# Decoder layer on one core: GpSimd's gathers of the expert stage each wait for the gather two places ahead

### What does this kernel compute?

```python
x = x + attention(layernorm(x), ...)          # 16 heads of 128, weights as 4-bit codes times scales
x = x + routed_by_token_id(layernorm(x), ...) # 4 gated MLPs, one per range of token ids
x = x + ffn(layernorm(x), ...)
# ffn, over T = 1024 tokens of width 256:
scores = sigmoid(xs @ router_w.T)             # 32 experts
_, idx = top_k(scores + bias, 4)
w = scores[idx] / (scores[idx].sum() + 1e-20)
out = sum over experts of (silu(xs @ wg) * (xs @ wu)) @ wd * combine[:, expert]
out = out + shared_mlp(xs)
```

### What was edited?

Two gathers of a set may be under way at once. Before a row, residual or result gather is issued, GpSimd waits for the semaphore of the gather two places earlier in the same set. The one semaphore of the residual gathers becomes two, taken in turn, and every engine that waited for all eight now waits for both. The earlier waits all stay.

```diff
+FLIGHT = 2
...
-        d_x2, d_xt = sem("d_x2"), sem("d_xt")
+        d_x2, d_xt = sem("d_x2"), [sem(f"d_xt{v}") for v in range(FLIGHT)]
...
             for n in range(ROWS):
                 wait(pool, t_x, n - min(STEPS, 4 + n // 6) + 1)
+                if n >= FLIGHT:
+                    pool.wait_ge(d_g[(n - FLIGHT) % STEPS], ((n - FLIGHT) // STEPS + 1) * 16)
                 pool.indirect_dma_start(out=xg[:, n % STEPS, :], out_offset=None, in_=h_dram,
...
             for t in range(NT):
                 pool.wait_ge(t_gu, SH + ROWS - STEPS - 2 + t)
+                wait(pool, d_xt[t % FLIGHT], t // FLIGHT * 16)
                 pool.indirect_dma_start(out=x_all[:, t, :], out_offset=None, in_=x2_dram,
-                                        in_offset=bass.IndirectOffsetOnAxis(ap=dest[:, t:t + 1], axis=0)).then_inc(d_xt, 16)
+                                        in_offset=bass.IndirectOffsetOnAxis(ap=dest[:, t:t + 1], axis=0)).then_inc(d_xt[t % FLIGHT], 16)
...
-            pool.wait_ge(d_xt, 16 * NT)
+            for v in range(FLIGHT):
+                pool.wait_ge(d_xt[v], 16 * NT // FLIGHT)
...
                 pool.wait_ge(y_done, needed[k])
+                if n >= FLIGHT:
+                    t_old, k_old = gather_order[n - FLIGHT]
+                    pool.wait_ge(d_yg[t_old][place_of(k_old)], 32 if k_old == 1 else 16)
                 apart(pool)
```

More of the change, by code:

```diff
@@ L1464, in _ @@
                 if k == TOPK - 1:
-                    pe.wait_ge(d_xt, 16 * NT)
+                    for v in range(FLIGHT):
+                        pe.wait_ge(d_xt[v], 16 * NT // FLIGHT)
                     pe.matmul(into, ident[:, :], x_acc[:, t, :], start=False, stop=True, skip_group_check=True).then_inc(t_cmb, 1)
@@ L2182, in _ @@
                 if j == USED - len(diag_order):
-                    dve.wait_ge(d_xt, 16 * NT)
+                    for v in range(FLIGHT):
+                        dve.wait_ge(d_xt[v], 16 * NT // FLIGHT)
                 if j + 3 < USED:
```

### Where does the old version spend its time?

The page is one execution under the profiler, slowest core; times in us unless marked ns, Lnnn a source line. Parts: engine busy times, 40 slices in busy tenths (PEclk is TensorE's granted clock), DMA queues, the critical chain, the costliest instruction groups (busy, mean ns, idle before and its releaser), DMA issues.

```text
span 519.8 us, 11360 instructions
## 1 busy us (share of the span) xinstructions
PE 486.8 (94%) x3222; PEld 431.2 (83%) x3222; DVE 384.7 (74%) x977; ACT 288.2 (55%) x804; POOL 201.9 (39%) x248
## 2 busy tenths in 40 slices
PE   6999999999999999999999999889987998999786
PEld 6789999999999998998998989689766566877575
DVE  5689978878878879879879888686866653344456
ACT  2667666667657666667657665565335455522222
POOL 4418613404404405305214216327045656365550
PEclk9999999999999999999999999999999999899999
DMA  7442211211201202202100992599933465345444
GB/s 198 119 116 58 76 32 32 71 30 30 78 23 43 75 13 58 73 1 61 40 0 24 350 314 83 161 306 303 307 107 118 142 216 155 113 137 162 140 158 157
DMA packets 63269, 60.77 MB, mean 117 GB/s; under 512 B 5552, under 2 KB 60544, under 8 KB 63104
## 3 DMA queue, kind: packets, MB, share of 16 engines
q1 hardware_dynamic: 59024, 49.64, 31.8%
q0 software_dynamic: 3936, 10.55, 7.2%
q10 hardware_dynamic: 272, 0.13, 0.1%
HBM read 47.82 MB, written 20.87 MB: 132 GB/s over the span
## 4 chain that ended last, share of the span: by engine, by line
PE 81%; DVE 6%; issue 4%; POOL 3%; ACT 2%; DMA 1%; another core or an unknown queue 1%; SPq 0%; DVEq 0%; ACTq 0%; POOLq 0%
PE bank L1006 18%; PE bank L1007 17%; PE bank L1008 17%; PE bank L1247 10%; PE bank L1255 6%; PE bank L1087 5%; PE bank L1251 2%; PE bank L1012 1%; PE bank L1381 1%; PE bank L1463 1%; POOL h_row L760 1%; PE bank L976 1%; PE bank L1285 1%; POOL xs_dram L829 1%
## 5 line engine op out<-in xcount | busy, mean ns | idle before, releaser
L720 POOL TENSOR_TENSOR w_lo<-st_c,w_hi 128x512 fp32r<-128x512 f32 x32 | 41.2, 1287 | 175.4 <-ACT w_hi L1476 175.4
L1513 ACT ACTIVATE prob<-bank,nmax 128x256 f32<-128x256 f32 x128 | 59.8, 472 | 74.1 <-DVE nmax L1776 73.6
L1247 PE MATMUL bank<-moe_w,xT 128*128 x252 | 66.7, 388 | 2.8 <-DVE xT L2073 2.4
L1776 DVE TENSOR_REDUCE nmax<-bank 128x2 f32<-128x512 f32 x64 | 44.0, 688 | 23.8 <-PE bank L1008 23.8
L1791 DVE TENSOR_SCALAR prob<-prob,rinv 128x256 f32<-128x256 f32 x128 | 57.6, 491 | 2.3
L1768 DVE SCALAR_TENSOR_TENSOR qk_lo<-bank,b_col,qk_hi 128x512 fp32r<-128x512 f32 x64 | 47.6, 744 | 14.7 <-ACT qk_hi L1505 14.7
L1505 ACT ACTIVATE qk_hi<-bank,b_col 128x512 fp32r<-128x512 f32 x64 | 44.2, 690 | 22.0 <-PE bank L1008 20.8
L1247 PEld LDWEIGHTS bank<-moe_w,xT 128*128 128x128 f32 x252 | 45.8, 192 | 9.9 <-issue 4.4
L1006 PE MATMUL bank<-hT_hi,w_lo 128*128 128x512 f32 x128 | 51.3, 401 | 1.4 <-DVE qk_lo L1768 1.2
L1007 PE MATMUL bank<-hT_lo,w_hi 128*128 128x512 f32 x128 | 50.7, 396 | 0.0
L1008 PE MATMUL bank<-hT_hi,w_hi 128*128 128x512 f32 x128 | 50.5, 394 | 0.0
(11 more groups left out here) (273 smaller groups left out, 1471.7 us busy)
## 6 DMA issues: line engine op xcount, KB each, us to landing
y_dram<-ysb SPq DMA_DIRECT2D x63, 128.0 KB
moe_w<-in_w_gate SPq DMA_DIRECT2D x8, 512.0 KB, 8.3
moe_w<-in_w_up SPq DMA_DIRECT2D x8, 512.0 KB, 7.8
moe_w<-in_w_down SPq DMA_DIRECT2D x4, 1024.0 KB, 9.1
st_c<-in_wq_codes SPq DMA_DIRECT2D x16, 128.0 KB
st_c<-in_wk_codes SPq DMA_DIRECT2D x16, 128.0 KB
st_c<-in_wv_codes SPq DMA_DIRECT2D x8, 256.0 KB
st_c<-in_wo_codes SPq DMA_DIRECT2D x8, 256.0 KB
```

The lines of the kernel that those rows point to most:

```text
L1247: mm = pe.matmul(o, xT_of(kt), w, start=kt == 0, stop=kt == KT - 1)
L1513: ex = act.activation(prob[:, i % 4, qt, :], bS[i % 2][:, qt * S:(qt + 1) * S], ACT.Exp, bias=nmax[:, i % 2, qt:qt + 1], scale=-1.0, accum ...
L1776: dve.tensor_reduce(nmax[:, i % 2, :], bS[i % 2][:, :].rearrange("p (q k) -> p q k", q=2), AX.X, ALU.min).then_inc(v_max, 1)
```

### How fast was the old version?

| what | value |
| --- | --- |
| median of three runs | 519.32 us (518.8 to 520.57) |
| the profiled execution | 521.5 us, its span 519.8 us |
| TensorE busy | 486.8 us, 94% of the span |
| GpSimd busy | 201.9 us, 39% |
| software DMA queue (the gathers and scatters) | 10.55 MB, 7.2% of 16 engines |
| 382 to 394 us | TensorE busy 8.66 of 12.00 us, DMA share 0.29 |
| 422 to 430 us | TensorE busy 7.17 of 8.00 us, DMA share 0.88 |
| 454 to 505 us | TensorE busy 44.43 of 51.00 us, DMA share 0.49 |

### What was predicted before the run?

TensorE was taken to bound the expert stage, busy 44.43 of 51.00 us, with gathers running ahead. Slack was to absorb the slower gathers, so the terms summed to about zero: 519.4 us, range 516.5 to 522.5 us.

### Faster or slower?

Run time went up by 1.9%.

The changed kernel takes 529.76 us (median of 10 runs, 528.33 to 532.11), the kernel before 519.52 us in the same comparison: ratio 1.0193, 95% interval 1.0162 to 1.0224. It is slower by about 2%; the predicted range was 516.5 to 522.5 us.

The account below looks back on a forecast made before the run.

Parts of the forecast that it names:

- what a pair of gathers costs: GpSimd's gathers under the limit: about 2.9 us landing plus 0.3 us overhead, 3.2 us a pair, 1.6 us per gather.
- that the gathers had slack in each set, so that nothing moves onto the path that sets the end: Row, result and residual gathers: rows keep some 5 us of lead, the last result gather slips 1 to 4 us; sum about zero.
- that bursts of gathers build no backlog that the limit could remove: Gather bursts, about 2.2 in flight: the longest landing, 3.1 us, hardly differs from the median, so the limit removes no backlog.
- A way to a faster kernel: Issue stalls: if instruction loads queued behind gathers, six stalls shortened by half a microsecond give 516 us; chance of faster 0.19.
- the last turn of gathered rows: TensorE's last turn starts at 439.9 us, the last row gather lands near 434.9 us, leaving some 5 us of lead.
- the named way to a slower kernel: Large write at 422 to 430 us doubles gather landings, TensorE waits 3 to 4 us, giving 523 us; chance of slower 0.23.
- the landing of a result gather: Result gathers in the expert stage: each lands 2.9 us after its issue, at longest 3.1 us.
- the rule that gather n leaves behind the landing of n - 2: GpSimd's gathers: the change takes no work away and only forbids a third gather in flight.
- a landing nearly doubled: Gathers between 422 and 430 us, beside a large write holding the DMA at 0.88, may take twice as long to land.

### Why was the prediction wrong?

The main cause: the limit turned GpSimd's gathers into a chain of round trips of 3.6 to 3.9 us for two, the last result gather started 17.75 us later (520.59 instead of 502.84 us), and the end waited for it. In each of four kernels whose result gathers were slowed, by the limit or by a pause, the span ended 8.0 to 8.1 us after the last result gather's start:

| kernel | last result gather starts | span ends |
| --- | --- | --- |
| limit on all sets (the change) | 520.59 us | 528.6 us |
| limit on the result gathers alone | 517.27 us | 525.3 us |
| no limit, a pause ahead of each gather | 524.85 us | 532.9 us |
| limit on all sets, landing wait directly ahead of the gather | 506.56 us | 514.7 us |

In the kernel before it is 17.0 us, because there TensorE's and VectorE's summing ends last.

- **The term that was mis-sized: what a pair of gathers costs.** It was put at 2.9 us of landing plus 0.3 us of overhead, 3.2 us, 1.6 us per gather. The 0.3 us is the gap between two gathers that wait for nothing. Behind a wait that has just been released, the gap in the chain is 0.87 us: the wait, then an empty instruction, then 0.72 us to the gather. A pair took 3.59 us there. Result gathers came 1.87 us apart and row gathers 1.93 us; some landings were longer, that of one row gather 4.97 us beside a write of 1,056 KB, with the DMA at a share of 0.90. With the wait moved directly ahead of the gather, at the same limit and with the row gathers' bounds check dropped, a pair took about 3.0 to 3.2 us near the end and the kernel 514.86 us instead of 529.76 us. That is the test of this step.
- **The step that failed with it: that the gathers had slack in each set, so that nothing moves onto the path that sets the end.** The sum allowed the last result gather 1 to 4 us of delay; it had 17.75 us. One half, 8.9 us, is the wider spacing over 31 gathers. The other half, 8.8 us, came from the row gathers: all sets leave through one in-order queue, and the first result gather moved from 453.74 to 462.57 us. The sum took each set by itself.
- **The step that missed the other way: that bursts of gathers build no backlog that the limit could remove.** It rested on landings that hardly vary. But in the kernel before, TensorE, VectorE and ScalarE stood still together for 2 to 4 us behind such bursts; with the limit these halts went away, TensorE's idle time from the last row turns to the last down product fell from 7.2 to 1.0 us, and its last down product started 13.4 us earlier, at 495.3 us. With three gathers allowed instead of two the halts were back and the time was that of before, 520.89 us. In the changed kernel the gain stayed hidden behind the gathers; where the gathers of the same limit came faster, it fits the 514.86 us against 518.19 us without a limit in the same comparison. A way to a faster kernel through such halts was named and put at 516 us, but tied to instruction loads queued behind gathers. The trace speaks against these: with the limit on the row and residual gathers alone, around a halt of 7.84 us, no packet of an instruction queue started between 463 and 486 us.
- **A misread row: the last turn of gathered rows.** It was read as 439.9 us from a view that ended at 442 us; over the whole execution it is 450.4 us. The lead of the row gathers was larger than the sum had it, and TensorE's last turn came at 445.7 us after the change, earlier and not later. So the named way to a slower kernel, TensorE starved of rows between 422 and 430 us and 523 us in all, is not what happened: TensorE's turns did wait for rows, 4.9 us in 7 waits, but its products still ended 13.4 us earlier, and the end hung on the result gathers. That the time went up, as this way said, had another cause.
- **What held:** the landing of a result gather, 2.7 us in the median (2.9 us before), the rule that gather n leaves behind the landing of n - 2, and a landing nearly doubled, 4.97 us, beside the large write.

### What carries over to other kernels?

A limit on transfers in flight makes a chain whose rate is landing plus the gap behind a released wait, and that gap has to be read from a place where the queue did wait, not from back-to-back issues. Multiply it by all transfers of the in-order queue, not by those of one set, and compare with the slack of the last reader. If such a limit is wanted, put the wait directly ahead of the transfer, with every other instruction before it: here that, with the row gathers' bounds check dropped too, was the difference between 529.76 and 514.86 us.

### What did the runs show of the hardware that was not expected?

- An indirect gather on GpSimd started 0.27 us after a write that it waited for when it followed the wait directly, and 0.77 to 0.80 us after it when an empty instruction or a register move stood between.
- With gathers 1.25 to 1.3 us apart and landing after 2.9 us, TensorE, VectorE and ScalarE halted together for 2 to 4 us every few gathers. With fifteen such gathers in a row a piece of 7.84 us stands in the chain, and GpSimd went on issuing through it. With at most two of a set in flight, 1.71 us apart or more on average, there were no such halts; with three there were; with 2.2 in flight, 1.38 us apart, they were shorter. The number in flight and the spacing weren't varied apart from each other. What in the gathers halts engines that take no part in them stays open: the trace puts most of these waits down to releasers outside the core's own records, and it shows no instruction load in the longest of them.
- After TensorE ran out of products, its granted clock averaged 0.63 of full speed between 496 and 524 us, between its levels of 1.2 and 2.4 GHz, and the summing matmuls took 634 ns in the median instead of 379 ns. The end hardly felt it: it followed the last result gather by 8.0 us here, and by 8.1 us in the kernel with the landing wait directly ahead of the gather, where these matmuls took 379 ns in the median.
